# Own event lists at both ends of a pipelined graph kernel, with the last batch's heads transposed

**Profile.** How to read it: one execution, slowest core, us unless ns; L and a number is a source line. 1 busy time by engine, 2 the same in 40 slices (tenths; PEclk the granted TensorE clock), 3 DMA queues, 4 the chain that set the end, 5 groups by cost and what they waited for, 6 DMA issues and landing times.

```text
span 673.5 us, 11235 instructions
## 1 busy us (share of the span) xinstructions
PE 628.7 (93%) x3037; PEld 435.6 (65%) x3037; DVE 519.5 (77%) x1406; ACT 459.7 (68%) x1040; POOL 149.4 (22%) x175
## 2 busy tenths in 40 slices
PE   5999888999999999999999999999999999998873
PEld 3777666767666676767676767676767766674330
DVE  4452536879798888888897979797988888889892
ACT  4222035878878686969696868788796868696981
POOL 8010010102112131313040403121121313121205
PEclk9899989999999999999999999999999999999677
DMA  4000012221212221213122221212122223131301
GB/s 113 1 0 17 0 48 63 49 57 44 71 45 65 58 69 51 75 39 86 39 73 52 63 63 47 75 39 71 43 70 55 63 52 76 25 87 36 100 2 31
DMA packets 38205, 35.57 MB, mean 53 GB/s; under 512 B 8096, under 2 KB 25376, under 8 KB 38176
## 3 DMA queue, kind: packets, MB, share of 16 engines
q1 hardware_dynamic: 38176, 35.23, 20.6%
HBM read 5.57 MB, written 4.19 MB: 15 GB/s over the span
## 4 chain that ended last, share of the span: by engine, by line
PE 73%; DVE 14%; issue 4%; DMA 3%; SPq 2%; ACT 1%; POOL 1%; DVEq 0%; POOLq 0%
PE psO L881 8%; PE psS L772 7%; PE psL L758 7%; PE psL L759 7%; PE psE L858 7%; PE psL L760 7%; PE psL L748 4%; PE psL L750 4%; PE psL L749 4%; PE psM L832 4%; DVE ET L1105 4%; DVE x L1043 3%; DMA Ks<-kl 2%; DVE stats L1030 2%; PE psL L823 2%
## 5 line engine op out<-in xcount | busy, mean ns | idle before, releaser
L586 ACT ACTIVATE Sm<-Sm,negmax 128x512 f32<-128x512 f32 x256 | 182.5, 714 | 45.1 <-DVE negmax L1055 44.7
L1055 DVE CUSTOM_DVE_ANT_0 Sm<-psS,mask 128x512 f32<-128x512 f32 x256 | 169.8, 687 | 31.5 <-PE psS L772 25.0
L1105 DVE TENSOR_TENSOR ET<-psE,maskT 128x512 f32<-128x512 f32 x240 | 157.8, 683 | 14.2 <-PE psE L858 13.9
L631 ACT ACTIVATE ET<-ET 128x512 f32<-128x512 f32 x256 | 154.7, 620 | 9.3 <-DVE ET L1105 8.0
L496 POOL TENSOR_TENSOR rstd<-var,minus_half 128x4 f32<-128x4 f32 x32 | 32.7, 1023 | 354.7 <-DVE var L1038 354.7
L858 PE MATMUL psE<-Qs,Ks 98*128 98x512 f32 x240 | 104.8, 459 | 2.6 <-DMA Qs<-Ml 1.0
L772 PE MATMUL psS<-Ks,Qs 96*128 96x512 f32 x256 | 97.8, 423 | 4.6 <-DMA Ks<-kl 4.3
L881 PE MATMUL psO<-ET,V 128*32 128x512 f32 x512 | 65.0, 624 | 0.6 <-ACT ET L631 0.6
L772 PEld LDWEIGHTS psS<-Ks,Qs 96*128 96x128 f32 x256 | 48.4, 192 | 24.1 <-DMA Ks<-kl 8.5
L858 PEld LDWEIGHTS psE<-Qs,Ks 98*128 98x128 f32 x240 | 45.8, 192 | 25.9 <-DVE ET L1105 14.9
L758 PE MATMUL psL<-PTh,Xh 128*128 128x512 f32 x128 | 57.7, 451 | 1.0 <-DVE z L1024 1.0
(11 more groups left out here) (176 smaller groups left out, 972.4 us busy)
## 6 DMA issues: line engine op xcount, KB each, us to landing
Qs<-qh SPq DMA_DIRECT2D x128, 64.0 KB, 2.0
Ks<-kh SPq DMA_DIRECT2D x128, 64.0 KB, 2.0
xin<-in_x_dram SPq DMA_DIRECT2D x16, 256.0 KB, 2.9
Qs<-ql SPq DMA_DIRECT2D x64, 64.0 KB, 2.0
Ks<-kl SPq DMA_DIRECT2D x64, 64.0 KB, 2.0
out_dram<-y SPq DMA_DIRECT2D x16, 256.0 KB, 2.3
E<-in_adj_dram SPq DMA_DIRECT2D x4, 256.0 KB, 4.0
Qs<-Mh SPq DMA_DIRECT2D x32, 4.0 KB
```

What stands on the lines that cost most here:

```text
L586: nc.scalar.activation(row if h < TH else E[:, h % 2, i, :], row, ACT.Exp, scale=-1.0, bias=negmax[:, h * NT + i:h * NT + i + 1], accum_ou ...
L631: nc.scalar.activation(ET[:, n, i, :], ET[:, n, i, :], ACT.Exp, scale=SCALE).then_inc(st_exp, 1)
L1055: V_.tensor_tensor_reduce(out=Sm[:, i % 2, :], in0=psS[i % 2][:, :], in1=mask[:, i, :], scale=-SCALE, scalar=3e38, op0=ALU.add, op1=ALU.mi ...
L1105: V_.tensor_tensor(ET[:, n, i, :], e_bank(b, n, i)[:, :], maskT[:, i, :], ALU.add).then_inc(t_ev[i % 2], 1)
```

**Timings so far.**

| what | value |
|---|---|
| median of three runs | 674.31 us |
| profiled execution: its time, its span | 675.34 us, 673.5 us |
| granted TensorE clock, mean | 0.972 |
| busy of the span: PE, DVE, ACT, POOL | 93%, 77%, 68%, 22% |
| busy us in 20 to 40 us: PE, DVE, ACT | 18.35, 11.17, 5.94 |
| busy us in 60 to 90 us: PE, DVE, ACT | 26.01, 12.78, 4.19 |
| busy us in 300 to 400 us: PE, DVE, ACT, clock | 99.03, 84.96, 79.99, 1.00 |
| busy us in 616 to 636 us: PE, DVE, ACT, clock | 15.55, 19.03, 17.43, 0.82 |
| busy us in 636 to 656.5 us: PE, DVE, ACT, clock | 17.02, 17.57, 16.55, 0.75 |

**Computes.**

```python
# layer 0, per batch; all of it is linear in x
h = x @ fc_in_w.T + fc_in_b
for _ in range(8):
    ax = adj @ h
    f = sigmoid(alpha)[:, None] * 0.5 * (ax - h) + h @ ((w * clip(d, 0, 1)) @ w.T) - h + x
    h = h + f / 8
x = layernorm(x + h)
# layer 1
q, k, v = split(x @ W)                                   # 4 heads of 32 features
scores = q @ k.T / sqrt(32) + where(adj == 0, -inf, 0)
x = layernorm(x + softmax(scores) @ v)
```

**Change tried.** Iterations 0 to 3 become one unrolled list (`..._FILL`) and the last two join the drain list; the loop in between walks a rearranged list. The four heads of batch 15 no longer form transposed scores: the exponentials of S are kept in `E`, TensorE transposes them, and ScalarE (even blocks) and VectorE (odd blocks) copy them to `ET`. Batch 15 has no MT. Its residual and its last normalisation are done by VectorE. `mask` and `maskT` are formed in the prologue, whose order is changed; `Ph` and one group of powers are copied by VectorE and `Pl` lies in `Ks`.

```diff
+PE_FILL = [ ("Z", 1, 0, 0), ("XT", 0, 0, 0), ("Z", 2, 0, 0), ("C", 2, 0, 0), ("C", 1, 0, 0), ("YT", 0, 0, 0),
+    ("J", 0, 0, 0), ("C", 0, 0, 0), ("YT", 1, 0, 0), ("J", 1, 0, 0), ("UT", 0, 0, 0), ("Z", 1, 0, 1),
+    ("X1T", 0, 0, 0), ("XT", 0, 0, 1), ("Q", 1, 0, 0), ("Z", 2, 0, 1), ("K", 2, 0, 0), ("C", 2, 0, 1),
...
 DVE_DRAIN = [
-    ("TR", 0, 1, 15), ("MT", 1, 0, 15), ("TR", 0, 2, 15), ("TR", 0, 3, 15), ("TR", 1, 0, 15), ("TR", 1, 1, 15),
-    ("TR", 1, 2, 15), ("TR", 1, 3, 15), ("TR", 2, 0, 15), ("TR", 2, 1, 15), ("TR", 2, 2, 15), ("TR", 2, 3, 15),
-    ("TR", 3, 0, 15), ("TR", 3, 1, 15), ("TR", 3, 2, 15), ("TR", 3, 3, 15), ("LN2A", 0, 0, 14), ("CB", 0, 0, 15),
-    ("LN2A", 0, 0, 15),
...
+    ("TR", 0, 3, 15), ("S", 2, 1, 15), ("S", 2, 2, 15), ("TR", 1, 1, 15), ("S", 2, 3, 15), ("TR", 1, 3, 15),
+    ("S", 3, 0, 15), ("S", 3, 1, 15), ("S", 3, 2, 15), ("S", 3, 3, 15), ("TR", 2, 1, 15), ("CB", 0, 0, 14),
+    ("TR", 2, 3, 15), ("TR", 3, 1, 15), ("LN2A", 0, 0, 14), ("TR", 3, 3, 15), ("CB", 0, 0, 15),
+    ("LN2A", 0, 0, 15), ("LN2B", 0, 0, 15),
...
+MOVED = ((-1, 0), (-1, 1),)
+def moved(b, h):
+    return isinstance(b, int) and (b - B, h // 2) in MOVED
...
-    for g in range(2):
-        for j in range(IPG):
-            iteration(g, j)
+    iteration(0, 0)
     with eng.Fori(2, NG - 1) as g:
         for j in range(IPG):
             iteration(g, j)
-    for j in range(IPG):
-        iteration(NG - 1, j)
     iteration(NG, 0)
...
@@ ScalarE: the copies of Ph go, the exponentials of a moved head go to E @@
-            for t in range(NT):
-                act.wait_ge(p_sb, t + 1)
-                nc.scalar.activation(Ph[:, t, :], P_sb[:, t, :], ACT.Copy).then_inc(p_hi, 1)
...
+                nc.scalar.activation(E[:, slot % 2, i, :] if moved(a, h) else row, row, ACT.Exp, scale=-1.0,
...
-                        nc.scalar.activation(ET[:, n, i, :], e_bank(b, n, i)[:, :], ACT.Copy).then_inc(t_ev[i % 2], 1)
+                        nc.scalar.activation(ET[:, n, i, :], e_bank(b, n, i)[:, :], ACT.Copy).then_inc(u_ev, 1)
...
@@ TensorE: a moved head is transposed instead of multiplied again @@
+                        if not moved(b, n):
                             last = mm(e_bank(b, n, i)[:, :], Ks[0:KT, n, i * P:(i + 1) * P], Qs[0:KT, n, :],
                                       start=True, stop=True)
                         else:
                             for t in range(NT):
                                 last = nc.tensor.transpose(e_bank(b, n, i)[:, t * P:(t + 1) * P],
+                                                           E[:, moved_before(b, n) % 2, t, i * P:(i + 1) * P],
+                                                           ident[:, :])
...
@@ VectorE, prologue @@
+            for t in range(NT):
+                dve.wait_ge(p_sb, t + 1)
+                V_.tensor_copy(Ph[:, t, :], P_sb[:, t, :]).then_inc(p_hi, 1)
...
+            mask_columns(0)
+            mask_columns(1)
             source_terms(0, 9)
             power_low(1, 0)
+            mask_rows()
...
@@ VectorE, batch 15 @@
+                        if isinstance(b, int) and b == B - 1:
+                            dve.wait_ge(x1_kept, b + 1)
+                            dve.wait_ge(c_ev, b + 1 + C_FREE)
+                            V_.tensor_tensor(att[:, :, :], att[:, :, :], x1res[:, parity, :, :],
+                                             ALU.add).then_inc(z_done, 1)
...
+                    elif kind == "LN2B":
+                        dve.wait_ge(y_out, 16 * b + Y_FREE)
+                        normalise(1, b, lambda t: att[:, t, :], lambda t: y[:, t, :]).then_inc(y_done, 1)
...
-                if isinstance(g, int) and g == 0 and j == 0:
-                    V_.tensor_scalar(mask[:, :, :], adj_sb, 0.0, NEG, ALU.is_equal, ALU.mult).then_inc(c_vec, 1)
-                    for m in range(NT):
-                        dve.wait_ge(a_mm, m + 1)
-                        V_.tensor_scalar(maskT[:, m, :], P_BANKS[m][:, :], 0.0, NEG, ALU.is_equal,
-                                         ALU.mult).then_inc(c_vec, 1)
```

More of the change, by code:

```diff
@@ L52 @@
 EPB = (L0_BANK.count(0), L0_BANK.count(1))
-PE_EVENTS = [
[9 rows of a table removed]
+PE_FILL = [
[25 rows of a table added]
+]
+ACT_FILL = [
[22 rows of a table added]
+]
+DVE_FILL = [
[20 rows of a table added]
+]
+POOL_FILL = [
+    ("XS", 0, 0, 0), ("LN1A", 0, 0, 0), ("KEEP", 0, 0, 0), ("XS", 0, 0, 1), ("LN1A", 0, 0, 1), ("XS", 0, 0, 2),
+    ("KEEP", 0, 0, 1), ("LN1A", 0, 0, 2), ("ADD", 0, 0, 0), ("LN2A", 0, 0, 0), ("XS", 0, 0, 3),
+]
+SP_FILL = [
+    ("XIN", 0, 0, 0), ("XIN", 0, 0, 1), ("STK", 0, 0, 0), ("XIN", 0, 0, 2), ("STK", 1, 0, 0), ("STK", 2, 0, 0),
+    ("STK", 3, 0, 0), ("MT", 0, 0, 0), ("STK", 0, 0, 1), ("MT", 1, 0, 0), ("STK", 1, 0, 1), ("XIN", 0, 0, 3),
+    ("STK", 2, 0, 1), ("MT", 0, 0, 1), ("STK", 3, 0, 1), ("STK", 0, 0, 2), ("MT", 1, 0, 1), ("STK", 1, 0, 2),
+]
+PE_EVENTS = [
[9 rows of a table added]
 ]
 ACT_EVENTS = [
[8 rows of a table removed]
[8 rows of a table added]
 ]
 DVE_EVENTS = [
[8 rows of a table removed]
[8 rows of a table added]
 ]
 POOL_EVENTS = [
-    ("LN2A", 0, 0, 3), ("XS", 0, 0, 0), ("KEEP", 0, 0, 1), ("LN1A", 0, 0, 0), ("ADD", 0, 0, 2),
+    ("KEEP", 0, 0, 2), ("LN1A", 0, 0, 1), ("ADD", 0, 0, 3), ("LN2A", 0, 0, 3), ("XS", 0, 0, 0),
 ]
 SP_EVENTS = [
-    ("MT", 0, 0, 2), ("STK", 3, 0, 2), ("XIN", 0, 0, 0), ("STK", 0, 0, 1), ("MT", 1, 0, 2), ("STK", 1, 0, 1),
-    ("OUT", 0, 0, 3), ("STK", 2, 0, 1),
+    ("STK", 2, 0, 2), ("MT", 0, 0, 2), ("STK", 3, 0, 2), ("XIN", 0, 0, 0), ("OUT", 0, 0, 4), ("STK", 0, 0, 1),
+    ("MT", 1, 0, 2), ("STK", 1, 0, 1),
 ]
 PE_DRAIN = [
[13 rows of a table removed]
[30 rows of a table added]
 ]
 ACT_DRAIN = [
[11 rows of a table removed]
[24 rows of a table added]
     ("OT", 0, 0, 15),
@@ L129 @@
 DVE_DRAIN = [
[12 rows of a table removed]
[26 rows of a table added]
 ]
 POOL_DRAIN = [
-    ("LN2A", 0, 0, 13), ("KEEP", 0, 0, 15), ("ADD", 0, 0, 14), ("LN2A", 0, 0, 14), ("ADD", 0, 0, 15),
-    ("LN2A", 0, 0, 15),
+    ("KEEP", 0, 0, 12), ("LN1A", 0, 0, 13), ("ADD", 0, 0, 11), ("KEEP", 0, 0, 13), ("LN2A", 0, 0, 11),
[3 rows of a table added]
 ]
 SP_DRAIN = [
-    ("STK", 3, 0, 14), ("MT", 0, 0, 14), ("STK", 0, 0, 15), ("MT", 1, 0, 14), ("STK", 1, 0, 15),
-    ("STK", 2, 0, 15), ("OUT", 0, 0, 13), ("STK", 3, 0, 15), ("MT", 0, 0, 15), ("MT", 1, 0, 15),
-    ("OUT", 0, 0, 14), ("OUT", 0, 0, 15),
+    ("OUT", 0, 0, 10), ("XIN", 0, 0, 14), ("STK", 2, 0, 12), ("XIN", 0, 0, 15), ("MT", 0, 0, 12),
+    ("STK", 3, 0, 12), ("STK", 0, 0, 13), ("MT", 1, 0, 12), ("STK", 1, 0, 13), ("OUT", 0, 0, 11),
+    ("STK", 2, 0, 13), ("STK", 3, 0, 13), ("MT", 0, 0, 13), ("STK", 0, 0, 14), ("MT", 1, 0, 13),
+    ("STK", 1, 0, 14), ("OUT", 0, 0, 12), ("STK", 2, 0, 14), ("STK", 3, 0, 14), ("MT", 0, 0, 14),
+    ("STK", 0, 0, 15), ("MT", 1, 0, 14), ("STK", 1, 0, 15), ("OUT", 0, 0, 13), ("STK", 2, 0, 15),
+    ("STK", 3, 0, 15), ("OUT", 0, 0, 14), ("OUT", 0, 0, 15),
 ]
@@ L158, with moved_before, schedule @@
 MPB = 4
-def schedule(table, drain, g, j):
-    if isinstance(g, int) and g == NG:
-        for kind, n, i, b in drain:
+MOVED = ((-1, 0), (-1, 1),)
+def moved(b, h):
+    return isinstance(b, int) and (b - B, h // 2) in MOVED
+def moved_before(b, h):
+    return sum(moved(b_, h_) for b_ in range(B - 2, B) for h_ in range(H) if (b_, h_) < (b, h)) \
+        if isinstance(b, int) else 0
+def schedule(fill, table, drain, g, j):
+    if isinstance(g, int) and g in (0, NG):
+        for kind, n, i, b in (drain if g else fill):
             yield kind, n, i, b, b % IPG
@@ L167, in schedule, with loads @@
         for kind, n, i, lag in table:
-            b = g * IPG + j - lag
-            if not isinstance(g, int) or b >= 0:
-                yield kind, n, i, b, (j - lag) % IPG
+            yield kind, n, i, g * IPG + j - lag, (j - lag) % IPG
 def after_first(b):
     return not isinstance(b, int) or b > 0
+def loads(b, g, parity):
+    return b // IPG + 1 if isinstance(b, int) else g + 1 + parity
 def run_iterations(eng, iteration):
-    for g in range(2):
-        for j in range(IPG):
-            iteration(g, j)
+    iteration(0, 0)
     with eng.Fori(2, NG - 1) as g:
@@ L274, in gnn_kernel @@
         Ph = Qs[:, :, :]
-        Pl = bass.AP(z, 0, [list(z[:, 0, 0, :].ap[0]), [N, NT], [1, N]])
+        Pl = Ks[:, :, :]
         def bank(name):
@@ L287, in gnn_kernel @@
         P_BANKS = psS + psE
+        A_BANKS = [psL[1], psO, psM, psO]
         in_w = sem("in_w")
@@ L346, in gnn_kernel @@
         t_ev = [sem("t_ev0"), sem("t_ev1")]
+        u_ev = sem("u_ev")
         o_mm = sem("o_mm")
@@ L378, in l0_free, with eviction @@
             return EPB[bank] * it + count
-        def by_vector(b, i):
-            return isinstance(b, int) and b >= B - 2 and i % 2 == 1
+        def eviction(b, h, i):
+            if moved(b, h) and i % 2 == 0:
+                return u_ev, moved_before(b, h) * (NT // 2) + i // 2 + 1
```

(197 more changed lines are left out.)

**Outcome.** Faster: a run takes 3.2% less time than it did.

The changed kernel takes 653.27 us (median of six runs, 651.91 to 654.81), the kernel before 675.25 us on the same chips: a ratio of 0.968, 95% interval 0.9666 to 0.9693. That is 22 us less, where the sum had 14.5 us less; the time lies inside the range, near its lower end.

The account below looks back on a forecast made before the run. TensorE was taken to bound the kernel from batch 0's loop work to the last layer-0 work, VectorE from about 616 us. The sum was 674.3 - 5 - 4.5 - 5 = 659.8 us; predicted 660, between 652 and 668.

Parts of the forecast that it names:

- the sum: Whole kernel: 5 us at the end's VectorE stretch, 4.5 behind it, 5 at the beginning, from 674.3 to 659.8 us.
- The direction: Whole kernel: faster by over 0.3% at chance 0.88, within 0.3% at 0.05, slower at 0.07.
- Both holes at the beginning together: Beginning: TensorE's 2.8 us wait for PTh and 3.5 us wait for x shrink; 5 us taken for both.
- Moving the high copies off ScalarE should take about 2 us: Beginning: taking these copies off ScalarE removes about 2 us of TensorE's 2.8 us wait for PTh.
- Interleaved layer-0 work should fill most of the wait for x.: Beginning: interleaved layer-0 work fills most of TensorE's 3.5 us wait for x.
- Nothing for the rearranged loop.: Loop: TensorE bounds it and no list can shorten it there, so no gain was taken.
- 98 of 100 busy: Batch 0's loop work to the last layer-0 work: TensorE busy over 98 us in 100, so it bounds.
- The stretch up to the last write of the transposed probabilities: End, from about 616 us: VectorE bounds, ScalarE close behind; both lose some 5 us, so the stretch ends 5 us earlier.
- The serial chain behind it: After that stretch: earlier batch 14 moments, and residual add and last normalisation on VectorE, save 4.5 us.
- the end as a whole: End: 5 us from the VectorE stretch and 4.5 us from the serial chain, 9.5 us together.
- The way to the other side: Loop and prologue: about 1.3 us wait per iteration (13 us), masks take back 5 us: 677.8 us; slower had chance 0.07.

**Why the prediction was right, and where its sum was not.**

The direction and the range held; the sum, 14.5 us, was 7.5 us short of the measured 22. The main cause of the outcome is the beginning: with the new prologue alone, and all lists as before, the kernel took 665.5 us against 675.5, 10 of the 22 us. TensorE's work had two holes there (times in which it waited), 2.8 us ahead of the first power of the matrix and 3.3 us ahead of batch 0's normalised `x`. The new prologue closed the first and cut the second to 1.2 us. Each had cost twice: as idle time, and as the half clock behind it. Filling just these two holes of the kernel before with transposes that nobody reads, so that the idle time stayed and the half clock went, gave 671.3 us against 675.5. Of the rest, the new lists for the beginning and the loop brought 4 us and the new end 8.

- *Both holes at the beginning together: 5 us forecast, 10 us measured.* This is the step that failed. I priced the holes as the view of waits gives them, 2.8 and 3.5 us, and took less than their sum. I left out the clock: the profile before shows 0.50 from 14.5 to 21.2 us, where the twelve matmuls of the first power take 5.5 us, and again from 86.1 to 89.5 us. With the first hole filled those twelve take about 3.1 us at clock 1.00, and by the two fillings together the kernel gained 4.2 us, most of what the sum lacked here. The Trainium skill, "TensorE: Matmul & The Clock Gate", Part 1, says that the array's clock is set by how busy TensorE has recently been; the trace agrees, with 1.00 before each hole, 0.50 behind it, and 1.00 throughout where the hole was filled.
- *"Moving the high copies off ScalarE should take about 2 us" of the wait for `PTh`.* The copies that the first power waits for ended only 0.9 us earlier in the trace of the change, and 1.8 us earlier in that of the new prologue alone. The rest of that hole was closed by other work that the new prologue puts ahead of the first power: feature powers and transposes for the masks.
- *"Interleaved layer-0 work should fill most of the wait for x."* It was not the interleaving. With the old lists and the new prologue the wait was already down from 3.3 to 1.2 us, and with the new lists it is 1.6 us. Taking the masks out of VectorE's way did it: they stood for 3.6 us between the last result of layer 0 and the mean and variance of batch 0.
- *Nothing for the rearranged loop.* The new lists for the beginning and the loop brought 4.1 us on top of the prologue (665.5 to 661.3 us). In the loop TensorE had waited 0.3 to 0.4 us per batch for the normalised `x`; after the change that wait is gone, which is worth 2.0 to 4.6 us over twelve batches: three traces with the old loop list take 427.8 to 429.6 us for them, five with the new one 425.0 to 425.8. I read "98 of 100 busy" as nothing left to win, but over 430 us a per cent is 4 us. What is left of the 4.1 us lies ahead of batch 3 and is not separated from the clock: in the trace with the old lists it fell to 0.50 at 78 us, with the new ones it did not, and it fell too in one trace of a kernel whose lists there are those of the change.
- *The stretch up to the last write of the transposed probabilities: 5 us forecast, 2 us measured (46.2 to 44.1 us).* VectorE's work in it fell by 3.9 us, from 41.7 to 37.8, with batch 14's moments now inside it, but its waits for scores from TensorE rose from 2.1 to 4.0 us. The forecast took VectorE alone as what bounds there; the chain of waits after the change runs through TensorE from 616.3 to 626.5 us, where batch 14's context matmuls stand ahead of the scores that VectorE waits for. TensorE's half clock (0.50 from 612.3 to 623.0 us) takes part in this, but by how much is not settled. The half clock did not come with the change: before, it was 0.50 from 628.7 to 639.5 us and again from 649.3 us on. And the stretch hardly followed it: with the hole ahead of batch 15's scores filled the half clock lasted some 7 us in place of some 11, and the stretch took 43.7 us; with the last normalisation on GpSimd it came back for 4 us more, and the stretch took 44.5.
- *The serial chain behind it: 4.5 us forecast, 4.8 us measured (17.0 to 12.2 us).* Right in size and mechanism. With the residual and the last normalisation put back on GpSimd the kernel took 655.8 us, 2.5 us more; the other 2 us are by the traces the earlier start of batch 14's normalisation, whose mean and variance VectorE now forms ahead of its last copy; no run separates that. With the whole end as before, the otherwise changed kernel took 661.3 us: the end as a whole is worth 8.0 us (6.8 between the traces of before and after), where 9.5 were forecast.
- *The way to the other side, a new wait in the loop and masks that delay the prologue,* did not come: TensorE's idle time in the loop fell from 4.1 to 0.7 us in 300, and layer 0 of batch 0 was done 5.5 us earlier.

**What to carry to other kernels.**

A hole in TensorE's work is to be priced with the granted clock of the stretches behind it, not only by its length in the view of waits: here holes of 2.8 and 3.3 us were followed by some 6 and 3.4 us of work at half clock. A hole can also be closed by moving other work into it, without making what it waits for any faster. A loop that runs for most of the span is to be read by its smallest regular wait times its trips, not by its busy share: here 0.3 to 0.4 us in each of twelve batches, whose loss was worth 2.0 to 4.6 us. Relief of one engine in a balanced stretch is worth only what the next engine lets through: 3.9 us less work on VectorE moved the end of its stretch by 2 us.

**What the runs showed of the hardware.**

The clock after a short hole is not the same in every execution: behind TensorE's wait for batch 0's `x` of 1.6 us the trace of the change shows 1.00 throughout, while a kernel with the same work up to there, different only in batch 15, shows 0.50 from 78 to 80 us, and its batch 1 is 1.6 us later (102.6 against 101.0 us).

Less work does not have to relieve TensorE: in the trace with 48 transposes fewer in batch 15 its clock was 0.50 from 631 to 640 us, where the change shows 1.00, and the 88 context matmuls from 595 us on took 13.4 us in place of 11.6. That the missing transposes are the reason is not shown: a run with all of them, in which GpSimd does the last normalisation, shows 0.50 from 631 to 635 us too.

GpSimd's subtract-and-multiply with one tensor input, and two numbers for each row, took 795 ns for 128x128 elements, VectorE's 342 ns from the same kind of buffer, a factor of 2.3. The Trainium skill, "GPSIMD Engine Reference", section 4.1, calls GpSimd about two times slower for two inputs and roughly at line rate for one. For two inputs the trace agrees (1.27 against 0.69 us for 128x512). For one input it depends on the operation: GpSimd's plain copy of 128x512 took 0.61 us, no more than VectorE's copies out of PSUM (0.68 us), but the subtract-and-multiply does not agree, and the measurement decides.
